# A fused AdaLN block (minGRU attention, grouped FFN) on 8 cores: another order of the front, split work moved to GpSimd, and another order of the own groups and the tail

## The chip, the cores and the metric

The kernel runs on one Trainium2 chip, one program on all 8 cores, without communication between them. Time is device microseconds of the slowest core. Engines: TensorE (PE), VectorE (DVE), ScalarE (ACT), GpSimd (POOL), SyncE (SP, which issues the loads).

## The reference

One transformer-like layer over x of 4 x 1024 tokens x 128 features; c gives six modulation vectors per batch (two shifts, two scales, two gates; a gate's magnitude is at least 0.25).

```
mod = silu(c) @ wmod                      # sa, ca, ga, sb, cb, gb
h   = layernorm(x)*(1+ca) + sa
xin = silu(h@W1 + b1); skip = silu(h@W2 + b2)          # 128 -> 512
z   = sigmoid(xin@Wz + bz); ht = xin@Wh + bh           # 512 -> 512
hs[t] = (1-z)*hs[t-1] + z*ht                           # scan over the tokens
x   = x + ga * ((skip + hs)@Wo + bo)
h   = layernorm(x)*(1+cb) + sb
xa  = (layernorm(h)*g + b) @ attn_w + attn_b + h       # feed-forward part
y   = gelu(xa@w1[e] + b1[e]) @ w2[e] + b2[e]           # expert e fixed by the block of 256 tokens
out = x + gb * gelu(y@next_w + next_b)
```

## The kernel before

**Split of the work.** Each core owns 512 tokens of one batch (half a batch row of 1024) and writes their output. The scan needs what lies before them, so each core also runs the 512 tokens ahead of its own (the "front", zeros for the first half), but only as far as the scan's last state. Tokens lie in tiles of 128: tiles 0 to 3 are the front, 4 to 7 the core's own. The own tokens are worked in three parts: part 0 is 256 tokens, parts 1 and 2 are 128 each. `GROUPS` are the front (group 0, 512 columns) and the three parts (groups 1 to 3). Features of width 512 are four planes of 128 (j).

**Products.** A float32 product is made from three f16 products that accumulate in a PSUM bank: high weight times high input, low weight times high input, high weight times low input. High parts (`w_hi`, `xm_hi`, `xin_hi`, `s_hi`) are a rounded copy, weights scaled by 64; low parts (`w_lo`, `xm_lo`, ...) are the difference, made by DVE or POOL with two inputs. In the tail a few products are plain float32.

**Order.** The code is one hand-written instruction list for each engine, with semaphores between them; an engine runs its list strictly in order. A wait at the head of an engine's list therefore holds all behind it. There are eight PSUM banks, so a plane's product often has to wait until another engine has read what was in its bank (`s_a`, `s_b`, `s_xin`, `s_skip` count those reads).

**The front on each engine.**
- SP loads lead (columns and front tiles), wmod1, w1, wz in four pieces, own tiles, w2, mid (modulation weights, attention weight wa, next weight wn), wh in two pieces, rows, wo and the experts' weights.
- DVE makes the layer norm's statistics (`norm1_stats`) in sets of two tiles (`X_SETS`), POOL the power -0.5 (`rsqrt`), DVE the normalised tiles n1 (`normalised1`). PE transposes them (`transpose_n1`), in turns of 2, 2 and 4 tiles. From the transposed bank ACT makes xm_hi (`turned1_high`), DVE xm (`turned1_full`) and xm_lo (`turned1_low`).
- PE then makes four xin planes of the front (`front_planes_high`, `front_planes_low`), ACT their silu twice (xin_hi and xin), DVE xin_lo (`front_low`).
- `gate_front(i)` is block i of the product with wz for the front: eight matmuls with xin_hi, then four with xin_lo, into banks 4 to 7; after block 3 the gate planes are complete. Between the blocks lie the modulation rows and the transposes of the own tiles.
- After block 3 come `own_planes` (w1 on the own tokens; the four banks' readers must be done), `skip_planes` (w2), and `hidden_front` (wh on the front, four planes). `keep_busy` are matmuls on zeros.
- ACT splits w2, wh, and later up0, up1 and wo; POOL splits w1 and wz; DVE makes all low parts.

**Gates and scan.** `gate_planes` on ACT makes z and a = 1-z from a gate plane by sigmoid, `driven` on DVE makes bb = z*ht from a hidden plane, `scanned` is the scan (`tensor_tensor_scan`), `summed` adds the skip into s32, `mixed_high` (ACT) and `mixed_low` (POOL or DVE) split it. PE's list for the own parts is: the four wz planes of group 1, its four wh planes; the four wz planes of group 2, wh planes 0 and 1, the output product of part 0 (`output_block(0, j)`), wh planes 2 and 3; group 3's wz and wh planes; the output product of part 1, and so on. A wz plane of group 3 may start once `driven(2, j)` has read the bank:

```
                else:
                    pe.wait_ge(s_b, J * (grp - 1) + j + 1)
```

**Tail, for each part.** `residual1` adds x; `stats2`, `moments2`, `variance2`, `centred2`, `modulated2` make h2; `stats3` to `variance3` are the second norm; POOL's `rsqrt` and `biased` serve them. PE transposes h2 (`turn_h2`), multiplies with wa (`attention`), DVE's `attended` makes xa, PE transposes it (`attention_turn`), ACT and DVE split it (`attended_high`, `attended_low`), PE multiplies with the expert's up weight (`expand_high`, `expand_low`), ACT's Gelu is `expanded`, PE multiplies with the folded weight (`contract`; `fold` makes down times next), ACT's last Gelu is `next_gelu`, DVE's `residual2` makes the result, which SP and ACT store.

## Time and profile before

| what | us |
|---|---|
| median of 3 runs | 82.73 (82.62 to 82.81) |
| the profiled execution | 82.41 |
| its span on the slowest core (core 1) | 80.9 |
| spans of the 8 cores | 79.2 to 80.9 |
| TensorE busy | 73.7 (91%) |
| VectorE busy | 56.3 (70%) |
| ScalarE busy | 46.4 (57%) |
| GpSimd busy | 23.2 (29%) |

A span runs from the first to the last instruction of a core; the execution's time includes some 1.5 us around it. Lengths of neighbouring instructions on an engine overlap a little, as the next one starts while the one before it drains; the pace from start to start is what counts in a row of them.

### The profile page before, as it was taken

What the parts mean: (1) busy time and instruction counts of PE and PEld (TensorE: products, weight loads), DVE (VectorE), ACT (ScalarE), POOL (GpSimd) and SP (SyncE); (2) the same over time, 40 slices, a digit from 0 to 9 for tenths busy, and PEclk for the clock granted to TensorE, in tenths of its full rate; (3) what the DMA queues carried; (4) which work ended last, traced back from release to release, by engine and by line L of the source; (5) the groups of instructions that cost most, each with busy time, mean ns of one, the idle gap of its engine ahead of it and who ended that gap; (6) DMA issues with size and microseconds to landing.
All of it is one profiled execution on the core that took longest, in us unless ns stands there. A gap on an engine that the chain in (4) does not pass through costs nothing.

```text
span 80.9 us, 2040 instructions; the slowest of 8 cores (79.2 to 80.9 us)
## 1 busy us (share of the span) xinstructions
PE 73.7 (91%) x602; PEld 51.3 (63%) x602; DVE 56.3 (70%) x159; ACT 46.4 (57%) x104; POOL 23.2 (29%) x41
## 2 busy tenths in 40 slices
PE   0999459999999999999999999999999999989950
PEld 0363324446464444454468898999999999669940
DVE  2077773979969987019999908998899998752330
ACT  3312226996330899999954740378357812884940
POOL 5015363950300000992000000335426602740000
PEclk9999999999999999999999999999999999999999
DMA  0747899987541000000000000000000000000022
GB/s 0 227 122 161 225 366 326 253 262 173 202 188 44 0 0 4 0 0 0 0 8 0 0 0 0 0 4 8 0 0 12 0 0 0 0 12 0 4 69 61
DMA packets 3035, 5.52 MB, mean 68 GB/s; under 512 B 336, under 2 KB 976, under 8 KB 3024
## 3 DMA queue, kind: packets, MB, share of 16 engines
q1 hardware_dynamic: 2880, 5.33, 22.7%
q8 instruction: 5, 0.08, 0.4%
q10 hardware_dynamic: 144, 0.07, 0.3%
q14 instruction: 6, 0.05, 0.2%
HBM read 5.13 MB, written 0.26 MB: 67 GB/s over the span
## 4 chain that ended last, share of the span: by engine, by line
PE 82%; DMA 8%; DVE 2%; issue 2%; ACT 1%; SPq 1%; POOL 1%; DVEq 0%; ACTq 0%; POOLq 0%
PE bank L872 15%; PE bank L873 15%; PE bank L876 15%; PE bank L938 9%; DMA w_raw<-w 8%; PE bank L1085 5%; PE bank L942 4%; PE bank L1071 2%; PE bank L1004 2%; PE bank L1032 2%; PE bank L1001 1%; PE bank L1057 1%; PE bank L905 1%; PE bank L1065 1%; PE bank L1058 1%
## 5 line engine op out<-in xcount | busy, mean ns | idle before, releaser
L876 PE MATMUL bank<-xin_lo,wh_hi 128*128 128x128 f16 (+2 forms) x64 | 15.9, 272 | 0.0
L872 PE MATMUL bank<-xin_hi,wh_hi 128*128 128x128 f16 (+2 forms) x64 | 15.9, 272 | 0.0
L873 PE MATMUL bank<-xin_hi,wh_lo 128*128 128x128 f16 (+2 forms) x64 | 15.9, 272 | 0.0
L599 DVE SCALAR_TENSOR_TENSOR bb<-bank,bh,z 128x128 f32<-128x128 f32 (+2 forms) x16 | 7.4, 465 | 6.2 <-ACT z L422 4.2
L307 POOL TENSOR_TENSOR rstd<-var_eps,minus_half 128x2 f32<-128x2 f32 (+1 forms) x10 | 6.6, 661 | 12.9 <-DVE var_eps L553 12.9
L422 ACT ACTIVATE z<-bank,lead_sb 128x128 f32<-128x128 f32 (+2 forms) x16 | 7.5, 472 | 4.3 <-PE bank L876 4.2
L872 PE MATMUL bank<-xin_hi,wz_hi 128*128 128x128 f16 (+1 forms) x48 | 9.8, 237 | 0.0
L876 PE MATMUL bank<-xin_lo,wz_hi 128*128 128x128 f16 (+1 forms) x48 | 9.8, 237 | 0.0
L873 PE MATMUL bank<-xin_hi,wz_lo 128*128 128x128 f16 (+1 forms) x48 | 9.8, 237 | 0.0
L319 POOL TENSOR_TENSOR s_lo<-wh_raw,s_hi 128x256 f16<-128x256 f32 (+1 forms) x7 | 4.4, 622 | 18.2 <-ACT s_hi L435 18.2
L313 POOL TENSOR_TENSOR xin_lo<-hs,xin_hi 128x512 f16<-128x512 f32 x4 | 4.5, 1158 | 11.6 <-ACT xin_hi L412 11.6
L881 PE MATMUL bank<-zeros 128*128 128x512 f16 x14 | 6.1, 581 | 1.9 <-DVE zeros L742 1.9
L876 PEld LDWEIGHTS bank<-xin_lo,wh_hi 128*128 128x128 f16 x64 | 6.3, 98 | 2.1
L424 ACT ACTIVATE a<-bank,minus_bz 128x128 f32<-128x128 f32 (+2 forms) x16 | 7.6, 473 | 0.0
L873 PEld LDWEIGHTS bank<-xin_hi,wh_lo 128*128 128x128 f16 x64 | 6.3, 98 | 2.0
L872 PEld LDWEIGHTS bank<-xin_hi,wh_hi 128*128 128x128 f16 x64 | 6.3, 98 | 2.0
L435 ACT ACTIVATE s_hi<-wh_raw 128x256 f16<-128x256 f32 (+1 forms) x8 | 2.9, 363 | 6.4 <-DVE wh_raw L625 6.4
L938 PE MATMUL bank<-xin_hi,wz_hi 128*128 128x512 f16 x16 | 6.1, 379 | 0.0
L938 PE MATMUL bank<-xin_hi,wz_lo 128*128 128x512 f16 x16 | 6.1, 379 | 0.0
L617 DVE TENSOR_TENSOR_SCAN hs<-a,bb 128x512 f32<-128x512 f32 x4 | 4.9, 1225 | 0.7 <-DVE bb L599 0.7
L625 DVE SCALAR_TENSOR_TENSOR wh_raw<-hs,skip 128x128 f32<-128x128 f32 (+1 forms) x12 | 4.8, 410 | 0.3 <-DVE hs L617 0.2
L389 ACT ACTIVATE xm_hi<-bank,shift,scale 128x256 f16<-128x256 f32 (+1 forms) x3 | 1.9, 635 | 5.4 <-PE bank L886 5.4
(140 smaller groups left out, 178.2 us busy)
## 6 DMA issues: line engine op xcount, KB each, us to landing
wz_raw<-wz SPq DMA_DIRECT2D x4, 256.0 KB, 7.3
wh_raw<-wh SPq DMA_DIRECT2D x2, 512.0 KB, 10.0
w_raw<-w SPq DMA_DIRECT2D x2, 256.0 KB, 6.6
up_raw<-up SPq DMA_DIRECT2D x2, 256.0 KB, 13.1
dn_raw<-dn SPq DMA_DIRECT2D x2, 256.0 KB, 12.9
mid_sb<-mid SPq DMA_DIRECT2D x1, 384.0 KB, 8.7
lead_sb<-lead SPq DMA_DIRECT2D x1, 271.5 KB, 3.3
lead_sb<-own SPq DMA_DIRECT2D x1, 256.0 KB, 7.0
```

The costliest lines, as they stand in the source:

```text
L307: nc.gpsimd.tensor_tensor(rstd[n][:, at], var_eps[n][:, at], minus_half[:, 0:len(tiles)], ALU.pow).then_inc(s_rstd[n], 1)
L313: nc.gpsimd.tensor_tensor(xin_lo[:, j, N:], xin_plane(1, j), xin_hi[:, j, N:], ALU.subtract).then_inc(s_xin_lo1, 1)
L422: nc.scalar.activation(z[:, j, at], gate_bank(grp, j), ACT.Sigmoid, scale=UNSCALE, bias=cols[:, C_BZ + j:C_BZ + j + 1]).then_inc(s_z, 1)
L424: nc.scalar.activation(a[:, j, at], gate_bank(grp, j), ACT.Sigmoid, scale=-UNSCALE, bias=minus_bz[:, j:j + 1]).then_inc(s_a, 1)
L599: nc.vector.scalar_tensor_tensor(out=bb[:, j, at], in0=hidden_bank(grp, j), scalar=bh64[:, j:j + 1], in1=z[:, j, at], op0=ALU.add, op1=ALU ...
L617: nc.vector.tensor_tensor_scan(hs[:, j, GROUPS[grp]], a[:, j, at], bb[:, j, at], state, ALU.mult, ALU.add).then_inc(s_scan, 1)
L625: nc.vector.scalar_tensor_tensor(out=out[:, j, part_cols(p)], in0=hs[:, j, GROUPS[p + 1]], scalar=UNSCALE, in1=skip[:, j, part_cols(p)], o ...
L872: nc.tensor.matmul(psum, w_hi[n][:, block, w_cols], v_hi, start=first, stop=False)
L873: nc.tensor.matmul(psum, w_lo[n][:, block, w_cols], v_hi, start=False, stop=False)
L876: return nc.tensor.matmul(psum, w_hi[n][:, block, w_cols], v_lo, start=False, stop=final)
L881: nc.tensor.matmul(psum[:], zeros[:, 0:P], zeros[:], start=True, stop=True)
L938: nc.tensor.matmul(bank[4 + j][:], w["wz"][:, i, plane(j)], xin_hi[:, i, 0:N], start=i == 0 and w is w_hi, stop=False)
```

## The change

In words:
- The statistics of the own tiles are made in one set of four (`X_SETS`); their n1 is made by POOL, no longer by DVE.
- ACT makes xm beside xm_hi for the front's two turns. All transposes of the front stand before the first front product. The low-part products of w1 are four with w_lo, then four with xm_lo.
- High parts of w2, wh, up0, up1 and wo are made by POOL instead of ACT; POOL makes wz block 0, then the two broadcasts, then blocks 1 and 2, and block 3 behind n1 and w2.
- PE's own and skip products stand before the front's last wz block. The own product runs w_hi and w_lo for all four planes, then xm_lo for all four. The transposes of the own tiles stand inside block 2.
- The next-bias product moves from the tail into `mean_of_attention`, and the fourth hidden plane waits for its reader.
- Group 1: wz and wh planes in turn. Group 2: the whole output product of part 0 stands between its wz planes and its four wh planes.
- New order of DVE, ACT, POOL and PE in groups 1 to 3 and in the tail: on DVE `residual1(0)`, `stats2(0)`, `centred2(0)` and `modulated2(0)` stand earlier against `driven(2, 2)` and `driven(2, 3)`, and `stats2(2)` stands ahead of `attended(0)`.
- The last part's contract uses bank 7, and its wait for the first Gelu is gone.

```diff
-X_SETS = (range(0, 2), range(2, 4), range(4, 6), range(6, 8))
+X_SETS = (range(0, 2), range(2, 4), range(4, 8))
...
-        down_bank = (bank[0], bank[4], bank[0])
+        down_bank = (bank[0], bank[4], bank[7])
...
+            def split_hi_whole(n, source=None):
+                nc.gpsimd.tensor_scalar(w_hi[n][:], (source or raw[n])[:], WSCALE, 1.0, ALU.mult, ALU.mult).then_inc(s_w_hi[n], 1)
...
+            def normalised1(k):
...
+                pool.wait_ge(s_rstd[1], k + 1)
+                for i in X_SETS[k]:
+                    nc.gpsimd.tensor_scalar(n1[:, i], x_all[:, i], mean_var[1][:, i, 0:1], rstd[1][:, i:i + 1],
+                                            ALU.subtract, ALU.mult).then_inc(s_n1, 1)
...
-            split_hi("wz", range(J))
+            split_hi("wz", range(1))
...
+            split_hi("wz", range(1, 3))
             rsqrt(1, 2, X_SETS[2])
-            rsqrt(1, 3, X_SETS[3])
+            normalised1(2)
+            pool.wait_ge(s_raw["w2"][0], 16)
+            split_hi_whole("w2")
+            split_hi("wz", range(3, J))
+            for i in range(J):
+                pool.wait_ge(s_raw["wh"][i // 2], 16)
+                nc.gpsimd.tensor_scalar(w_hi["wh"][:, i], raw["wh"][:, i], WSCALE, 1.0, ALU.mult, ALU.mult
+                                        ).then_inc(s_w_hi["wh"], 1)
             own_low()
+            for n in ("up0", "up1"):
+                pool.wait_ge(s_raw[n][0], 16)
+                split_hi_whole(n)
+            pool.wait_ge(s_wo_gated, 1)
+            split_hi_whole("wo", wo_gated)
...
+            def turned1_full(k):
+                act.wait_ge(s_n1T_psum, k + 1)
+                nc.scalar.activation(xm[:, turn_cols(k)], turned1_bank[k], ACT.Identity, scale=scale1[:],
+                                     bias=shift1[:]).then_inc(s_xm, 1)
...
             for k in range(2):
                 turned1_high(k)
+                turned1_full(k)
             front_planes()
-            split_hi("w2")
-            hidden_weight_high()
             turned1_high(2)
...
-            gate_planes(1)
+            gate_planes(1, range(2))
             mixed_high(0, 0)
+            gate_planes(1, (2,))
             mixed_high(0, 1)
+            gate_planes(1, (3,))
+            mixed_high(0, 2)
             gate_planes(2, (0,))
-            mixed_high(0, 2)
-            gate_planes(2, range(1, 3))
             mixed_high(0, 3)
-            gate_planes(2, (3,))
+            gate_planes(2, range(1, J))
...
             driven(2, 0)
+            residual1(0)
             scanned(2, 0)
+            stats2(0)
             driven(2, 1)
+            moments2(0)
             summed(1, 0)
             scanned(2, 1)
-            summed(1, 1)
-            residual1(0)
-            stats2(0)
-            driven(2, 2)
-            moments2(0)
-            driven(2, 3)
-            scanned(2, 2)
             variance2(0)
             centred2(0)
+            driven(2, 2)
+            summed(1, 1)
+            scanned(2, 2)
+            modulated2(0)
+            driven(2, 3)
             summed(1, 2)
             scanned(2, 3)
-            modulated2(0)
+            stats3(0)
             summed(1, 3)
-            stats3(0)
             mixed_low(1, 1)
...
             variance2(1)
+            stats2(2)
             centred2(1)
-            next_bias_column()
+            moments2(2)
+            variance2(2)
+            modulated2(1)
             attended(0)
-            stats2(2)
-            modulated2(1)
-            moments2(2)
+            centred2(2)
+            modulated2(2)
             stats3(1)
-            variance2(2)
-            centred2(2)
+            stats3(2)
             moments3(1)
+            moments3(2)
+            variance3(1)
+            variance3(2)
             attended_low(0)
...
             def own_planes():
                 free = ((s_xin, 1), (s_ab, 1), (s_rows, 1), (s_xm, 3))
-                pe.wait_ge(s_ab, 1)
                 pe.wait_ge(s_xm_hi, 3)
                 for j in range(J):
                     pe.wait_ge(*free[j])
-                    product(bank[j][:], "w1", 0, plane(j), xm_hi[:, N:], xm_lo[:, N:], True, True,
-                            low=(s_xm_lo, 3)).then_inc(s_xin_psum, 1)
+                    for w in (w_hi, w_lo):
+                        nc.tensor.matmul(bank[j][:], w["w1"][:, 0, plane(j)], xm_hi[:, N:], start=w is w_hi, stop=False)
+                pe.wait_ge(s_xm_lo, 3)
+                for j in range(J):
+                    nc.tensor.matmul(bank[j][:], w_hi["w1"][:, 0, plane(j)], xm_lo[:, N:], start=False, stop=True
+                                     ).then_inc(s_xin_psum, 1)
...
             transpose_n1(0)
             keep_busy(bank[0], 1)
+            transpose_n1(1)
+            keep_busy(bank[0], 1)
             front_planes_high(0)
-            transpose_n1(1)
-            keep_busy(bank[6], 2)
+            keep_busy(bank[6], 1)
             front_planes_high(1)
             front_planes_low()
...
             modulation_rows()
             shift_through_attention()
-            gate_front(2)
+            gate_front_high(2)
             pe.wait_ge(s_xin, J)
             transpose_n1(2)
-            gate_front(3)
+            gate_front_low(2)
             own_planes()
             skip_planes()
+            gate_front_high(3)
+            gate_front_low(3)
             hidden_front()
             for j in range(J):
                 gate_plane(1, j)
-            for j in range(J):
                 hidden_plane(1, j)
             for j in range(J):
                 gate_plane(2, j)
-            for j in range(2):
-                hidden_plane(2, j)
             for j in range(J):
                 output_block(0, j)
-            for j in range(2, 4):
+            for j in range(J):
                 hidden_plane(2, j)
...
             fold(1, range(2))
+            fold(1, range(2, J))
             attention_turn(0)
-            fold(1, range(2, 3))
             turn_h2(1)
-            fold(1, range(3, J))
             expand_high(0, 0)
             expand_low(0, 0)
             attention(1)
+            turn_h2(2)
             expand_high(0, 1)
             expand_low(0, 1)
-            turn_h2(2)
+            attention(2)
             attention_turn(1)
-            attention(2)
             contract(0, range(1))
...
```

## Rows read from the trace of the kernel before

**Rows 1.** The page, parts 1 and 4: busy us by engine; the chain's shares.

```profile
PE 73.7 (91%) x602; PEld 51.3 (63%) x602; DVE 56.3 (70%) x159; ACT 46.4 (57%) x104; POOL 23.2 (29%) x41
...
PE 82%; DMA 8%; DVE 2%; issue 2%; ACT 1%; SPq 1%; POOL 1%; DVEq 0%; ACTq 0%; POOLq 0%
```

**Rows 2.** Table of stretches, core 1: start:end, length, busy us by engine.

```profile
12.30:30.88 18.58, 18.57 (x89) 9.11 (x90) 15.48 (x42) 12.48 (x21) 4.66 (x6) 1.00 0.52 155
30.88:41.46 10.58, 10.58 (x51) 4.98 (x50) 5.91 (x12) 10.55 (x19) 4.50 (x4) 1.00 0.01 2
41.46:51.94 10.48, 10.48 (x97) 9.29 (x96) 8.14 (x14) 3.90 (x10) 0.67 (x1) 1.00 0.00 0
51.94:63.95 12.01, 12.01 (x218) 12.01 (x215) 11.34 (x38) 7.85 (x24) 5.59 (x10) 1.00 0.02 4
63.95:80.90 16.95, 13.77 (x124) 11.86 (x121) 8.93 (x38) 8.47 (x26) 3.42 (x7) 1.00 0.06 17
```

**Rows 3.** Chain that ended last, front: start us, length us, what.

```profile
1.97 6.10 DMA w_raw<-w
...
13.98 1.73 PE bank L938 x8
```

**Rows 4.** Timeline, ScalarE, core 1, front: start us, length us, what.

```profile
10.06 0.56 ACT L389 ACTIVATE xm_hi<-bank,shift,scale 128x256 f16<-128x256 f32 x1 [1.57 <-PE bank L886]
12.78 0.69 ACT L396 ACTIVATE xin_hi<-bank,lead_sb 128x512 f16<-128x512 f32 x1 [2.16 <-PE bank L905]
...
23.38 0.78 ACT L389 ACTIVATE xm_hi<-bank,shift,scale 128x512 f16<-128x512 f32 x1 [2.48 <-PE bank L886]
26.61 2.63 ACT L401 ACTIVATE hs<-bank,lead_sb 128x512 f32<-128x512 f32 x4 [2.46 <-PE bank L876]
```

**Rows 5.** Timelines of VectorE and GpSimd, core 1; last row GpSimd, core 0.

```profile
14.15 1.08 DVE L589 TENSOR_TENSOR xin_lo<-xin,xin_hi 128x512 f16<-128x512 f32 x1 [1.39 <-ACT xin L396]
...
18.44 0.68 DVE L589 TENSOR_TENSOR xin_lo<-xin,xin_hi 128x512 f16<-128x512 f32 x1
...
10.64 1.25 POOL L300 TENSOR_SCALAR wz_hi<-wz_raw 128x512 f16<-128x512 f32 x2 [1.78 <-DMA wz_raw<-wz]
...
14.68 1.32 POOL L333 TENSOR_SCALAR silu_wide<-ones,silu_c 128x128 f32<-128x128 f32 x1
15.98 0.79 POOL L333 TENSOR_SCALAR lb_wide<-ones,lead_sb 128x128 f32<-128x128 f32 x1
...
15.85 0.37 POOL L333 TENSOR_SCALAR lb_wide<-ones,lead_sb 128x128 f32<-128x128 f32 x1
```

**Rows 6.** Timelines of TensorE and VectorE, core 1, 48 to 63 us.

```profile
48.01 0.27 PE L872 MATMUL bank<-xin_hi,wh_hi 128*128 128x256 f16 x1
...
54.62 0.22 PE L872 MATMUL bank<-xin_hi,wh_hi 128*128 128x128 f16 x1
...
55.96 0.28 PE L1004 MATMUL bank<-wo_hi,s_hi 128*128 128x128 f16 x2
...
48.43 0.48 DVE L599 SCALAR_TENSOR_TENSOR bb<-bank,bh,z 128x256 f32<-128x256 f32 x1 [1.93 <-PE bank L876]
...
55.58 0.35 DVE L599 SCALAR_TENSOR_TENSOR bb<-bank,bh,z 128x128 f32<-128x128 f32 x1
...
59.17 0.32 DVE L599 SCALAR_TENSOR_TENSOR bb<-bank,bh,z 128x128 f32<-128x128 f32 x1
...
62.88 0.31 DVE L599 SCALAR_TENSOR_TENSOR bb<-bank,bh,z 128x128 f32<-128x128 f32 x1
```

**Rows 7.** Timelines of VectorE, TensorE and ScalarE, core 1, tail.

```profile
68.24 0.29 DVE L542 BATCH_NORM_STATS2 stats<-bank 128x6 f32<-128x128 f32 x1
...
69.50 0.39 DVE L686 SCALAR_TENSOR_TENSOR xa_lo<-bank,xa_hi 128x256 f16<-128x256 f32 x1
...
71.22 0.27 PE L1024 MATMUL bank<-ident,h 128*128 128x128 f32 x1
...
78.09 0.37 ACT L463 ACTIVATE g<-bank,next_bias 128x128 f32<-128x128 f32 x1 [0.63 <-PE bank L1085]
```

107 lines of the change are left out of this document (42 added, 65 removed).

## The prediction, made before the change was run

> **What bounds the kernel now.** I read the busy line of the page first: TensorE (PE) is busy 91% of the span, VectorE (DVE) 70%, and the chain that ended last is mostly PE [rows 1]. Then the table of stretches on core 1, the slowest, which says where that holds [rows 2]. From 12.3 to 63.95 us PE never pauses: 18.57 of 18.58, 10.58 of 10.58, 10.48 of 10.48, 12.01 of 12.01 us. Only the first 12.3 us and the last 16.95 us (PE busy 13.77) contain waits. DVE is at 11.34 of 12.01 us in the fourth stretch, so there it is a second bound, hidden only because PE is never behind it. So a new front can gain only what PE waits before 12.3 us. A new order in the middle gains nothing on PE by itself; it can open new waits there, and it can shape the tail.
>
> All prices below are from core 1; the sum is made against its span of 80.9 us.
>
> **The front, up to the first hidden plane** (PE starts it at 30.88, the end of the first stretch of [rows 2]). The start stays bound by the transfer of w1, which lands at 8.07 [rows 3], so the first front matmuls stay where they are, near 9.15. Behind them the second half of x now comes earlier. Its transposes no longer stand behind those matmuls, and ScalarE (ACT) makes both xm_hi and xm of a half, so xm_hi of the second half, at 10.06 before [rows 4], starts near 8.85 and xm of it ends near 9.85. The four w1_lo products can start at 10.25 (w1_lo is ready at 10.1), the four products with xm_lo at 11.1, and ACT's first xin_hi at 11.6 instead of 12.78 [rows 4]. That ends near 12.3, and the first wz block starts at 12.4 instead of 13.82 (13.98 as the chain counts it [rows 3]): 1.4 us gained.
>
> What this must cover: PE's work from there to the hidden planes is unchanged, four wz blocks of 2.59 (8 matmuls in 1.73 [rows 3], so 4 more in 0.86), 2.59 each for the own and skip products, 1.5 for rows and transposes; 17.05 in all. Without waits it would end at 29.45. But four waits appear:
> - Own tiles' n1. It moves to POOL, behind the rsqrt; the statistics of four tiles in one set end near 17.0, rsqrt near 17.8. POOL's price for 128x128 with a pointer scalar is 0.37 alone (core 0), 0.79 and 1.32 beside DVE [rows 5]. Bounds for four: 1.5 and 5.3 us. DVE has two two-input operations until 18.8, so I take two tiles at 0.8 and two at 0.37: ready at 20.2, and PE reaches the transposes at 20.4. No wait; at 5.3 it would be 2.7 us.
> - xm_hi of the own tiles takes 0.78 [rows 4]. Before, wz block 3 (2.59) covered it; now only the xm_lo-type products of block 2 (0.86) do. ACT starts near 21.1 and ends 21.9; PE is free at 21.7: 0.35 with the semaphore.
> - Their xm (0.81 on DVE) and xm_lo (0.69): ready 23.6, 24.0 beside POOL, against PE at 23.8: 0 to 0.35, I take 0.2.
> - The own products now stop all four planes in a last round. ACT's first own plane (0.69, four in 2.63 [rows 4]) therefore ends near 25.0 while PE finished issuing at 24.8, and the skip product needs its bank: 0.4.
>
> Sum 0.95 of the gain of 1.4 is given back: the hidden planes start at 30.5 instead of 30.88, **-0.4** (bounds -1.4 and +2.3). w2_lo, wz_lo(3) and wh_lo end near 24.8, 25.6 and 28.3, ahead of their use. POOL's six further high parts (w2, wz block 3, wh, 0.62 each [rows 5]) end near 24.5, the later up and wo parts wait for nothing that hurries. Beside POOL a two-input DVE operation took 1.08 instead of about 0.68 [rows 5]; seven such meetings make 2.8 us, which lies under the 4 us by which wh_lo is early.
>
> By the Trainium skill, SBUF — State Buffer, "Who interferes with whom", the one of the two that starts second is blocked for the whole of the other instruction, and that speaks against moving these jobs to POOL. The trace shows about 0.4 of POOL's 0.62, so not the whole in each meeting; by the full block xm_lo would be 0.2 later and the forecast 84.8.
>
> **Hidden planes and group 1.** The next-bias product (two small fp32 matmuls) moves from the tail into the middle: **+0.24** there; what the tail loses by it is in the tail's sum. ACT, freed of the five splits ahead of its own planes, gives z about 2 us earlier, so DVE starts its first driven plane near 33.6. That only lengthens DVE's idle time, because PE makes a plane per 2.59 us. The wait of the fourth plane for next_bias (ready near 36.5) is long met at 38.8. Group 1 in turn (wz, wh, wz, wh) is again 10.48 of PE [rows 2]; each wait on a and b is met by over 1 us. It ends at 51.8.
>
> **Groups 2 and 3: the step that decides.** Before, PE went on with the hidden planes 0 and 1 of group 2 at 54.62, then the output product at 55.96 [rows 6]. DVE's driven(2,0) came at 55.58, straight behind summed(0,3) and with no idle time ahead of it [rows 6]. Now all four output blocks (1.34) come first. In the new order the last low part s_lo of block 3 (scan 0.75, sum, ACT 0.42, POOL 0.67 in a row) ends near 55.6, so the blocks wait **+0.2**. Hidden plane (2,0) starts near 56.0 and ends 0.67 later. From the last matmuls of such a plane to DVE takes 0.42 (next plane at 48.01, DVE at 48.43 [rows 6]), so driven(2,0) starts at 57.05 instead of 55.58. DVE is done with summed(0,3) at 54.35: 2.7 us idle in an engine that was the second bound. residual1(0) can't fill them, as it is queued behind driven(2,0).
>
> From there DVE's queue, by start-to-start paces of the same operations: driven 0.25, residual1 0.34, scan 0.40 (after 0.1 to 0.2 for the product), stats 0.41, driven 0.25, moments 0.2, sum 0.22, scan 0.40, variance and centred 0.57, driven(2,2) at +3.3; its own 0.25, sum 0.21, scan 0.40, modulated 0.73 bring driven(2,3) to +4.65, at 61.7. Before it stood at +3.6 (59.17 less 55.58 [rows 6]): residual1 and the whole of centred and modulated are now ahead of it. PE's gate planes (3,2) and (3,3) need those two for their banks. PE is there at 60.0 and 60.65; they are free near 60.5 and 62.15: **+1.5**. Behind PE, ACT's sigmoids of group 3, the Gelu table and everything later are late too. PE ends group 3 at 65.5 instead of 63.95. Bounds: +0.5 if DVE runs 1 us ahead of my paces, +2.0 if POOL disturbs it; the queue of the same operations to driven(3,0) took 7.3 us (62.88 less 55.58 [rows 6]) and I count 6.9, so I keep 1.5.
>
> **Tail.** From 65.5 PE does output(1), transposes, residual, output(2), folds and attention(0) in 3.25 us. Part 2's statistics now stand ahead of attended(0). They wait for output(2), at 69.05, before 68.24 [rows 7]; the xa_lo of part 0, 69.50 before [rows 7], falls to 72.5, behind eight DVE operations that follow attended(0). PE's expand of part 0 waits for it, and the transpose of h2's last tile, 71.22 before [rows 7], stands behind that: 73.2. From there the chain (attention(2), attended(2), expand, contract) has the length of before, so the last Gelu is at 80.0 instead of 78.09 [rows 7]. Tail 17.3 against 16.95: **+0.35** (bounds -0.9, if part 2's earlier statistics count in full, and +1).
>
> **Sum.** -0.4 + 0.24 + 0.2 + 1.5 + 0.35 = +1.9: span 82.8. The profiled execution itself took 82.41 (1.5 around its span), so 84.3; the median of the runs is 0.3 above it, 82.73, so the median after is **84.6 us**.
>
> **Rivals.**
> - The DVE keeps up (faster): with the two waits for b gone, -0.4 + 0.24 + 0.2 in the middle and -0.9 in the tail, 81.9. For it: DVE's work is the same in amount, and before it had 0.67 us in hand over the stretch. Against: hidden(2,0) itself comes 1.5 us later. It decides for faster if driven(2,3) is done by 60.6 instead of 62.0. Chance 0.22.
> - The front keeps its 1.4 (no wait for own or skip): +0.9, 83.6. For it: each of its waits is under 0.45 us, near my error. Chance 0.14.
> - POOL pays 1.32 for each n1 tile: PE waits 2.7 at the own transposes; 84.6 + 2.7 = 87.3. Chance 0.07.
> - All cancels out: a part of the waits for b is gone and the tail gains a little, 82.7. Chance 0.07.
> - The forecast, 84.6, own range 83.9 to 85.4: chance 0.50.
>
> A measurement of this kernel can't tell under about 0.2% (0.17 us) from no change. Faster is the first rival, 0.22; same the cancelling one, 0.07; slower the rest, 0.71. The range 81.8 to 85.8 leaves out the POOL rival and about half of the faster one, 0.17; cases of both signs are in it, and 83.9 to 85.4 is the forecast's own.
>
> **What would show it.** Right: PE's first wz block near 12.4 and the first hidden plane near 30.5, with waits of 0.3 to 0.4 before own and skip products; driven(2,0) near 57 after 2.7 us idle on DVE; PE waiting about 1.5 us for DVE's bb at the wz planes of group 3; the last h2 transpose near 73. Wrong: PE busy without a pause to the end of group 3, or a wait of over 1 us for n1. The forecast falls if DVE's queue of group 2 runs over a microsecond faster than the paces above, or if the new tail order saves what the middle loses.

## The result and the profile after

The changed kernel takes 89.26 us (88.81 to 90.41) against 82.68 (82.47 to 82.81) for the kernel before on the same chip: a ratio of 1.0759, 95% interval 1.0712 to 1.0806. The forecast was 84.6. The ratio, here and below, is of the fast executions of both kernels, so it is not quite the ratio of the medians. The profiled execution took 89.05 us. Spans and granted clocks of three of the cores:

```profile
core 0: 85.7 us, clock 1.000
...
core 2: 87.5 us, clock 0.980
core 3: 87.1 us, clock 0.980
```

Core 2 is the slowest. Its page has these lines beside [rows 1]: TensorE does the same work plus waits, and the chain runs through PE for 51% of the span instead of 82%.

```profile
PE 77.2 (88%) x602; PEld 51.7 (59%) x602; DVE 59.6 (68%) x152; ACT 41.9 (48%) x98; POOL 30.8 (35%) x52
...
PEclk9999999999999999999999999999999999659999
...
PE 51%; DVE 20%; issue 12%; POOL 5%; DMA 4%; ACT 3%; DVEq 1%; POOLq 0%; ACTq 0%
```

The table of stretches, core 2, cut where the same work begins and ends. The columns are start:end, length, busy us of PE, PEld, DVE, ACT and POOL with their instruction counts, the granted clock, the DMA share and GB/s. From top to bottom: first wz block to first hidden plane; hidden planes; group 1; groups 2 and 3; tail:

```profile
12.93:32.41 19.48, 17.93 (x83) 8.23 (x84) 14.44 (x35) 10.70 (x19) 9.73 (x13) 1.00 0.49 159
32.41:43.12 10.71, 10.71 (x53) 5.12 (x52) 10.26 (x14) 6.91 (x12) 6.04 (x7) 1.00 0.01 2
43.12:53.60 10.48, 10.48 (x97) 9.30 (x95) 9.04 (x15) 3.85 (x10) 1.14 (x2) 1.00 0.00 0
53.60:67.50 13.90, 12.78 (x219) 12.15 (x217) 10.43 (x35) 7.56 (x24) 5.04 (x9) 1.00 0.01 3
67.50:87.50 20.00, 15.30 (x121) 12.53 (x118) 9.38 (x37) 8.01 (x26) 3.14 (x6) 0.91 0.05 15
```

Before, on core 1, the first wz block began at 13.82 and the tail at 64.00 ([rows 2] cuts at 12.30 and 63.95), so the same stretches were 17.06, 10.58, 22.54 (groups 1 to 3 together) and 16.9 long. The span grew by 6.6 us: -0.9 at the start, +2.4 in the front, +0.1 in the hidden planes, +1.8 in the groups, +3.1 in the tail. The groups and the tail have nearly the same length on all eight cores (groups 24.30 to 24.38, tail 18.8 to 18.9), except core 2's tail of 20.0. Core 3, at the same mean clock, lost its time in the start: its first wz block began at 14.10.

**Start.** On the median core the first wz block began at 12.56 after and 12.75 before, a gain of 0.2 where the forecast had 1.4. The new order does shorten the way from the first product to the first wz block, from 4.4 to 3.3 us. But it puts all transposes ahead of the first product, and so that product now waits for the second pair of normalised tiles: on the median core it starts at 9.25 instead of 8.39. On core 1, from which the gain was read, the weight w had landed late and the first product stood at 9.15 anyway. TensorE's first product with w, core 2, before and after:

```profile
8.31 0.60 PE L895 MATMUL bank<-xm_hi,w_hi 128*128 128x256 f16 x4 [0.59 <-ACT xm_hi L389]
...
9.57 0.60 PE L904 MATMUL bank<-xm_hi,w_hi 128*128 128x256 f16 x4
```

**Front.** TensorE's timeline, core 2, at the instructions with idle time ahead of them (in the brackets), then GpSimd's:

```profile
21.68 0.30 PE L895 MATMUL bank<-ident,n 128*128 128x128 f32 x1 [0.37 <-POOL n L310]
22.45 0.30 PE L895 MATMUL bank<-ident,n 128*128 128x128 f32 x1 [0.48 <-POOL n L310]
23.88 0.38 PE L923 MATMUL bank<-xm_hi,w_hi 128*128 128x512 f16 x1 [0.26 <-ACT xm_hi L403]
25.92 1.02 PE L926 MATMUL bank<-xm_lo,w_hi 128*128 128x512 f16 x4 [0.15 <-DVE xm_lo L599]
27.23 0.38 PE L881 MATMUL bank<-xm_hi,w_hi 128*128 128x512 f16 x1 [0.28 <-ACT hs L420]
...
17.61 1.36 POOL L317 TENSOR_TENSOR rstd<-var_eps,minus_half 128x4 f32<-128x4 f32 x1 [2.36 <-DVE var_eps L566]
19.16 3.15 POOL L310 TENSOR_SCALAR n<-lead_sb,mean_var,rstd 128x128 f32<-128x128 f32 x4 [0.19 <-POOL rstd L317]
```

By starts and paces (as in the prediction, a wait is the start less what the pace of the products before it would give) PE waits 1.23 us for n1, 0.43 for xm_hi, 0.31 for xm_lo, 0.45 for hs: the last three close to the 0.35, 0.2 and 0.4 foreseen. For n1 no wait was foreseen. The forecast had n1 ready at 20.2; it was ready at 22.3. Of these 2.1 us, 0.8 are the price of the tiles: GpSimd takes 0.78 us for each, the last two with VectorE idle, so 0.37 was not its price for this form (two pointer scalars, that is, scalars read from memory, one value for each partition; the 0.37 of [rows 5] has one). The other 1.3 us are a later begin, 19.2 instead of 17.8: the power function takes 1.36 us for four columns, where it took 0.70 for two, and the statistics end 0.5 later, as does all of core 2, TensorE too.

**Middle.** TensorE and VectorE:

```profile
62.77 0.22 PE L881 MATMUL bank<-xin_hi,wz_hi 128*128 128x128 f16 x1 [0.35 <-DVE bb L613]
64.15 0.22 PE L881 MATMUL bank<-xin_hi,wz_hi 128*128 128x128 f16 x1 [0.55 <-DVE bb L613]
...
59.19 0.35 DVE L613 SCALAR_TENSOR_TENSOR bb<-bank,bh,z 128x128 f32<-128x128 f32 x1 [2.61 <-PE bank L885]
...
63.66 0.35 DVE L613 SCALAR_TENSOR_TENSOR bb<-bank,bh,z 128x128 f32<-128x128 f32 x1
```

driven(2,0) follows 2.61 us of idle time (forecast 2.7), driven(2,3) comes 4.47 behind it (forecast 4.65, 3.6 before [rows 6]), and PE waits for bb at exactly the two gate planes named, 0.51 and 0.70 us, so 1.2 where 1.5 was forecast. Ahead of them it waits 0.28 us for s_lo (forecast 0.2) and 0.27 for a(1,3), the gate of group 1's last plane, which was not foreseen.

**Tail.** VectorE, TensorE and ScalarE, core 2:

```profile
72.38 0.60 DVE L693 SCALAR_TENSOR_TENSOR xa<-bank,rstd,h_biased 128x128 f32<-128x128 f32 x2
...
74.59 0.42 DVE L700 SCALAR_TENSOR_TENSOR xa_lo<-bank,xa_hi 128x256 f16<-128x256 f32 x1
...
74.20 0.27 PE L1074 MATMUL bank<-xa_hi,up_hi 128*128 128x256 f16 x1 [0.65 <-ACT xa_hi L462]
75.16 0.53 PE L1082 MATMUL bank<-xa_lo,up_hi 128*128 128x256 f16 x2 [0.37 <-DVE xa_lo L700]
...
75.95 0.42 PE L1041 MATMUL bank<-ident,h 128*128 128x128 f32 x1
76.17 0.42 PE L1074 MATMUL bank<-xa_hi,up_hi 128*128 128x256 f16 x1
...
84.74 0.37 ACT L482 ACTIVATE g<-bank,next_bias 128x128 f32<-128x128 f32 x1 [0.64 <-PE bank L1100]
```

The clock behind it (the column before the last two):

```profile
75.00:78.50 3.50, 3.34 (x15) 2.81 (x16) 0.68 (x3) 1.29 (x5) 0.66 (x2) 0.54 0.03 7
```

xa_lo of part 0 starts 7.09 us into the tail (before, 5.50: [rows 7] less 64.00), as forecast. Right behind the idle stretches of 0.46, 0.65 and 0.37 us TensorE's granted clock falls: it is 0.54 from 75.0 to 78.5, near its lower level, and a 256-wide product has a pace of 0.21 us instead of 0.11. Core 0 has the same waits at a clock of 1.00, a tail of 18.85 and a pace of 0.11. So on core 2 the fall costs 1.15 us. The slowest core of a run is often one with such a fall, here or in the start: over the four executions the mean clock of 13 of 32 cores was below 0.99.

**A collision that was not foreseen.** VectorE, core 2:

```profile
32.00 1.25 DVE L746 TENSOR_TENSOR rows_sb<-rows_sb,gates 128x128 f32<-128x128 f32 x1
33.35 4.01 DVE L749 TENSOR_TENSOR xg<-lead_sb,rows_sb 128x128 f32<-128x128 f32 x4
```

Four gated x planes take 4.01 us; on core 0 before they took 0.90. GpSimd's own_low ran beside them, 4.79 us for four. The two engines went nearly in turn: a VectorE operation, 0.2 us apart alone, came every 1.0 us, a GpSimd one every 1.2 us. This is the full block of the Trainium skill, SBUF — State Buffer, "Who interferes with whom", and the trace agrees with it here, more than the prediction had allowed.

### The profile page after: what moved, and what is told of

It is laid out like the page before. It is cut to its first block, busy times and chain, and to the rows that moved or that the text cites. A ratio compares the mean times of both kernels' runs of the same rounds, so it can differ in the third digit from the quotient of the medians.

```text
span 87.5 us, 2032 instructions; the slowest of 8 cores (85.1 to 87.5 us)
## 1 busy us (share of the span) xinstructions
PE 77.2 (88%) x602; PEld 51.7 (59%) x602; DVE 59.6 (68%) x152; ACT 41.9 (48%) x98; POOL 30.8 (35%) x52
## 4 chain that ended last, share of the span: by engine, by line
PE 51%; DVE 20%; issue 12%; POOL 5%; DMA 4%; ACT 3%; DVEq 1%; POOLq 0%; ACTq 0%
PE bank L881 11%; PE bank L885 10%; PE bank L882 10%; PE bank L1100 4%; DMA lead_sb<-lead 4%; DVE stats L555 3%; POOL rstd L317 2%; DVE mean_var L560 2%; POOL n L310 2%; PE bank L952 2%; DVE bb L613 2%; PE bank L1082 2%; DVE xin_lo L603 1%; DVE xm_lo L599 1%; DVE var_eps L566 1%
## 5 line engine op out<-in xcount | busy, mean ns | idle before, releaser
L317 POOL TENSOR_TENSOR rstd<-var_eps,minus_half 128x2 f32<-128x2 f32 (+2 forms) x9 | 6.6, 737 | 11.6 <-DVE var_eps L566 11.6
L881 PEld LDWEIGHTS bank<-xin_hi,wz_hi 128*128 128x128 f16 x48 | 4.7, 98 | 1.8 <-issue 1.5
```

The costliest lines, as they stand in the source:

```text
L317: nc.gpsimd.tensor_tensor(rstd[n][:, at], var_eps[n][:, at], minus_half[:, 0:len(tiles)], ALU.pow).then_inc(s_rstd[n], 1)
L881: nc.tensor.matmul(psum, w_hi[n][:, block, w_cols], v_hi, start=first, stop=False)
```

## The experiments

In each, "the front" is the stretch from first wz block to first hidden plane (17.07 before, 19.38 after, medians of the eight cores), "groups" that from group 1 to the last product of group 3 (22.54 before, 24.36 after), "tail" the rest (16.9 before, 18.85 after at full clock). Each experiment ran beside the kernel before, which took 82.20 to 82.73 us there, and its ratio is against that. But the executions of one kernel spread by over 1 us, because some of its cores fall to the lower clock. So an edit is judged first by the stretch that it touches, in the profiled execution, and by the time second.

### Is the collision on the gated planes the cause? (xg_clear)

```diff
+            pool.wait_ge(s_xg, PT)
             own_low()
```

> The changed kernel, with one more wait: GpSimd begins the own group's low parts only when the gated x planes of the first group are written, so that its two-input operations no longer lie beside VectorE's. My theory (each of the two engines' two-input operations waits for the other's): the four gated planes, 4.01 us beside own_low, take 0.9 us again, driven(0, 0) comes some 3 us sooner than 37.9, while own_low starts about 3 us later; the span itself gains only what hidden planes or driven products wait for, and since TensorE goes on with hidden planes meanwhile, I expect 88.6 to 89.4, no change to 0.6 us faster. Rival A (the late gated planes are the cause of most of the 6.6 us, because everything that VectorE does later comes late): 85.5 to 87. Rival B (own_low is itself what the path waits for, since mixed values of the first group need it): slower, 90 to 91.

Measured: 88.73 us, ratio 1.0784 (1.0721 to 1.0846), against 1.0759 for the changed kernel: no difference. The collision is gone, and nothing moved (core 2):

```profile
32.01 0.90 DVE L750 TENSOR_TENSOR xg<-lead_sb,rows_sb 128x128 f32<-128x128 f32 x4
...
42.75:67.08 24.33, 23.04 (x314) 21.47 (x313) 18.39 (x49) 11.40 (x33) 6.16 (x10) 1.00 0.01 2
67.08:85.90 18.82, 14.06 (x121) 11.57 (x118) 9.38 (x37) 7.96 (x26) 3.13 (x6) 1.00 0.05 16
```

The most striking row of the profile after, 3 us lost on VectorE, costs 0.05 us of the groups: it lies under hidden planes. Rival A falls.

### Normalised values back on VectorE (n1_dve)

```diff
             rsqrt(1, 2, X_SETS[2])
-            normalised1(2)
...
             for j in range(2, J):
                 front_low(j)
+            normalised1(2)
```

> The changed kernel with the own tiles' normalised values made by VectorE again, behind the low parts of the front. On GpSimd the four took 3.15 us (0.78 each) from 19.16 and ended at 22.3. My theory: on VectorE they take about 1.3 us (0.31 to 0.37 each) from about 20.0, end near 21.3 and save the wait of TensorE for them, up to 1.2 us: 88.0 to 88.6. Rival (the own group's high parts on ScalarE and the low parts on VectorE are equally late, so the wait moves on to them): 89.0 to 89.5.

Measured: 87.75 us, 1.0639 (1.0571 to 1.0706). The front fell from 19.38 to 18.4 us (medians of the cores), a gain of 1.0, near the 1.23 that TensorE had waited. xm_lo no longer met GpSimd either (0.69 instead of 1.12 us), and its wait went too. The time lies below the range expected. The groups took 24.15, 0.2 less, but the tail 19.2, 0.35 more, so the stretches give 0.9 and the rest is within the spread.

### Second group's order back (group2)

```diff
-            for j in range(J):
-                output_block(0, j)
-            for j in range(J):
-                hidden_plane(2, j)
+            for j in range(2):
+                hidden_plane(2, j)
+            for j in range(J):
+                output_block(0, j)
+            for j in range(2, 4):
+                hidden_plane(2, j)
```

Beside it, the gate planes (2,0) to (2,2) stand together on ScalarE again, and VectorE has its order of before from driven(2,0) to mixed_low(1,1).

> The changed kernel with the second group's hidden planes, output blocks and gate planes in the order of before (on TensorE two hidden planes, four output blocks, two hidden planes; VectorE's and ScalarE's orders with them). My theory (TensorE's waits of 0.27, 0.28, 0.51 and 0.70 us there are for a(1,3), s_lo and the biases that this order brings too late): 1.5 to 1.8 us less, 87.4 to 87.8. Rival (VectorE is late by the gated planes and stays late whatever the order): 0 to 0.5 us less, 88.8 to 89.3.

Measured: 87.41 us, 1.0574 (1.0495 to 1.0652). The groups, core 1:

```profile
42.24:65.04 22.80, 22.70 (x313) 21.39 (x312) 19.28 (x50) 11.37 (x33) 6.33 (x10) 1.00 0.01 2
```

1.57 of the 1.83 us are gone: the step that the prediction called decisive held in place and mechanism, and nearly in size. The edit puts back three engines' orders at once, so it does not tell their shares.

### The tail's orders back, all and in parts (tail_old, tail_xa, tail_pe_act, tail_dve_pool)

All four engines' orders of before:

> The changed kernel with the tail of before on all four engines, from the fold of the second group's first products on. The tail took 20.0 us (67.50 to 87.5) against 16.95. My theory (half of the 3.05 is the new order's own: attention of tile 2 behind expand(0), so the last tile's chain starts later; the rest a fall of TensorE's clock that the idle stretch behind turn_h2(2) brings): with the old order both go, 86.2 to 86.9. Rival A (the order costs nothing, the clock alone does, and it falls as well in the old order): 88.8 to 89.3. Rival B (the tail is late because what it needs of VectorE is late from earlier on): 88.0 to 88.7.

```profile
66.53:83.50 16.97, 13.60 (x121) 11.63 (x118) 8.97 (x37) 8.29 (x26) 3.06 (x6) 1.00 0.06 17
```

Measured: 86.34 us, 1.0410 (1.0343 to 1.0478). The tail is 16.97 us on core 0 and at most 17.01 on the others: the whole 1.9 us is order, and rival B (late from earlier on) falls. No core's tail was lengthened by the clock.

VectorE's attended(0) and attended_low(0) alone:

```diff
             centred2(1)
+            attended(0)
             moments2(2)
             variance2(2)
             modulated2(1)
-            attended(0)
             centred2(2)
+            attended_low(0)
             modulated2(2)
...
-            attended_low(0)
```

> The changed kernel with one edit in the tail, on VectorE alone: attended(0) right behind centred2(1), and attended_low(0) ahead of modulated2(2), as before; the orders of the other engines stay new. My theory (the tail waits for xa of tile 0: attention_turn(0), 0.46 us, then 0.65 and 0.37 us at expand(0)): the first expansion comes 0.6 to 1.0 us sooner behind the last output block than the 6.70 us of the changed kernel, and the tail takes 17.9 to 18.3 instead of 18.85 us: 88.3 to 88.7. Rival A (half the tail's price is TensorE's order, the last tile's turn and attention behind both expansions of tile 0): the first expansion sooner, the end the same, 89.0 to 89.4. Rival B (all of it is this edit): 87.2 to 87.6.

Measured: 87.23 us, 1.0577 (1.0497 to 1.0657). The first expansion came 0.7 us sooner, the tail took 18.5 us, 0.35 less, short of the 0.55 to 0.95 expected. The time fell by more, 1.5 to 2 us; only 2 of 32 cores were below a clock of 0.99 here, which can be the reason.

TensorE's and ScalarE's tail orders back, then the complement, VectorE's and GpSimd's (in the latter, summed(2,j) behind residual1(1), tile 2's statistics behind attended(0), biased(1) ahead of rsqrt(2,2)):

> The changed kernel with the tail orders of before on TensorE and ScalarE; VectorE's and GpSimd's stay new. With all four old the tail took 16.95 us, with all new 18.85, with attended(0) alone put back on VectorE 18.5. My theory (most of the 1.9 us is TensorE's order: turn_h2(2) and the last tile's attention lie behind the first tile's expansion, and with VectorE's late xa in front they come late for the tile that ends the kernel): 17.2 to 17.9 us, 86.9 to 87.6. Rival (VectorE's order holds it all, since xa of tile 0 still comes 0.65 us late and everything behind it waits in turn): 18.4 to 19.0, 88.4 to 89.2.

> The changed kernel with the tail orders of before on VectorE and GpSimd; TensorE's and ScalarE's stay new: the complement of the run whose tail stayed at 18.8 us. If the tail's 1.9 us are VectorE's order alone, as that run says, the tail takes 16.8 to 17.3 us, 86.0 to 86.8. Rival (either new order by itself costs most of it, because each waits for the other's tile order): 18.0 to 18.8, 87.5 to 89.

The tails, core 3 of the first and core 2 of the second, each in a fence of its own, with the last h2 transpose and the last Gelu:

```profile
67.12:85.90 18.78, 14.16 (x121) 11.70 (x118) 9.30 (x37) 8.23 (x26) 3.13 (x6) 1.00 0.05 16
...
75.98 0.27 PE L1043 MATMUL bank<-ident,h 128*128 128x128 f32 x1
...
83.15 0.37 ACT L482 ACTIVATE g<-bank,next_bias 128x128 f32<-128x128 f32 x1 [0.64 <-PE bank L1102]
```

```profile
66.67:84.10 17.43, 13.54 (x122) 11.40 (x118) 9.07 (x37) 7.91 (x26) 3.05 (x6) 1.00 0.06 17
...
73.49 0.27 PE L1041 MATMUL bank<-ident,h 128*128 128x128 f32 x1
...
81.30 0.37 ACT L482 ACTIVATE g<-bank,next_bias 128x128 f32<-128x128 f32 x1 [0.63 <-PE bank L1100]
```

Measured: 89.20 us, 1.0762 (1.0705 to 1.0819), and 87.81 us, 1.0495 (1.0410 to 1.0579). TensorE's order alone gains nothing; VectorE's and GpSimd's give 1.42 of the 1.9 us back; the other 0.46 takes both. My theory of TensorE's order fell. (87.81 lies above the time expected, as some cores fell to the lower clock or began late; the tail at 17.4 is just above its range.)

The last tile shows what each order does. Take its tail in two pieces, cut at the transpose of its h2. Medians of the eight cores, us:

| kernel | to the last h2 transpose | from it to the last Gelu | tail |
|---|---|---|---|
| before | 7.22 | 6.87 | 16.9 |
| changed | 8.20 | 7.86 | 18.85 |
| all four orders of before | 7.19 | 7.02 | 17.0 |
| attended(0) and its low part back | 7.03 | 8.66 | 18.5 |
| TensorE's and ScalarE's back | 8.86 | 7.17 | 18.8 |
| VectorE's and GpSimd's back | 6.82 | 7.80 | 17.4 |

So the new order of VectorE and GpSimd brings the transpose 1.4 to 1.7 us later (8.20 against 6.82, 8.86 against 7.19): VectorE runs its queue strictly in order, and part 2's statistics, which need the last output block, stand ahead of what the attention of parts 0 and 1 needs. With attended(0) alone put back the transpose is early, but TensorE then stands 0.64 us for the xa of part 1, which is queued behind the same statistics. The new order of TensorE brings the transpose 0.4 to 0.7 us earlier and makes the way behind it 0.7 to 0.8 us longer, as four products of part 0's contract and two transposes now stand behind the last part's expansion: from there to the last product it takes 3.6 us instead of 2.5. The two nearly cancel.

### The fall of the clock in the tail (tail_warm)

```diff
             turn_h2(1)
+            pe.wait_ge(s_x1, 2)
+            keep_busy(bank[0], 3)
             expand_high(0, 0)
```

> The changed kernel with three more warm-up products (128x512, 0.22 us each) in TensorE's idle stretch of 0.65 us ahead of the first expansion; nothing else. My theory (on some cores the granted clock falls right behind the idle stretches before expand(0), and that costs the slowest core 1.15 us: tail 20.0 instead of 18.85): with the stretch filled no core's tail goes above 19, the products themselves cost 0 to 0.1, 88.1 to 88.5. Rival (the fall has another cause, such as the stretch of narrow f32 products ahead of it): the tail still takes 20.0 on some cores, 89.1 to 89.5.

Measured: 88.62 us, 1.0734 (1.0659 to 1.0810). All eight tails took 18.80 to 18.89, none 20.0; over four executions 3 of 32 cores were below 0.99, against 13 of 32. That speaks for the idle stretch as what brings the fall, though some cores never fell with it unfilled, and all counts are of four executions. The time itself doesn't resolve from the changed kernel's: the profiled run's slowest core (clock 0.98) had its fall in the start instead, first wz block at 14.03.

### The front alone (front_only, front_xg)

The new front with the orders of before in group 1, group 2 and tail:

> The changed kernel with the orders of before in the first group, the second group and the tail: what is left is the new front (start, own and skip products ahead of the last wz block, GpSimd's high parts and normalised values). My theory (the parts add up: 1.6 us were the second group's order, 1.9 the tail's, some 2.2 the front's): the tail takes 16.9 us and the two groups 22.8, the first hidden plane stays near 31.9 on the median core, and the run takes 85.0 to 85.5 us. The 0.25 us that the groups still took above 22.54 with the second group's old order are then either the first group's new order (gone here) or the late gated planes (still here). Rival (the front's delay is taken up by waits that these orders had anyway): 83.5 to 84.5.

```profile
12.67:32.13 19.46, 17.92 (x83) 8.20 (x83) 14.45 (x35) 10.68 (x19) 10.12 (x13) 1.00 0.47 157
42.85:66.06 23.21, 22.74 (x313) 21.30 (x312) 19.28 (x49) 11.34 (x33) 5.95 (x10) 1.00 0.01 2
66.06:83.30 17.24, 13.48 (x121) 11.57 (x118) 9.41 (x38) 8.65 (x26) 3.37 (x7) 1.00 0.06 17
```

Measured: 85.88 us, 1.0393 (1.0316 to 1.0469), above the 85.0 to 85.5 expected. The parts nearly add up, but with group 1's old order the groups took 23.21, more than the 22.80 with its new one, and the tail 17.3 instead of 16.9. TensorE waits 0.62 us there for a(2,0), at the first hidden plane of group 2, and 0.5 in the tail for bb. On ScalarE a(2,0) stands behind mixed_high(0,2) in this kernel, ahead of it before; that one place was not put back. Are late gated planes behind it? The same kernel with the wait of the first experiment:

> The new front with the old orders behind it (the run in which the two groups took 23.21 us against 22.54 before, and the tail 17.31 against 16.9), and with GpSimd's own_low held until the gated x planes are written. My theory (these 0.67 and 0.4 us come of the gated planes' 4.0 us on VectorE, for the first driven product begins 3 us later against the same TensorE): 22.5 to 22.7 and 16.9 us, 84.6 to 85.2 against 85.9. Rival A (they come of the front's late weights and low parts): still 23.2 and 17.3, 85.7 to 86.1. Rival B (own_low, 3 us later, delays the mixed values): 24 and more, 86.5 to 88.

Measured: 85.62 us, 1.0398 (1.0333 to 1.0464), groups 23.22, tail 17.3: rival A. My theory fell; the gated planes cost nothing here either.

### The rest of the front (block3_back, front_three)

The last wz block ahead of the own product again:

```diff
             gate_front_low(2)
+            gate_front_high(3)
+            gate_front_low(3)
             own_planes()
             skip_planes()
-            gate_front_high(3)
-            gate_front_low(3)
...
```

> The changed kernel with the last wz block of the front back ahead of the own product (its planes split earlier too, by GpSimd behind those of blocks 1 and 2, by VectorE ahead of xm); all else as changed, GpSimd's normalised values too. The front from its first wz block to its first hidden plane took 19.0 to 19.5 us in the changed kernel, 17.06 before, and 18.0 to 18.4 with the normalised values on VectorE. My theory (the rest above 17.06 is TensorE's waits for xm_hi, 0.43, xm_lo, 0.31 on most cores, and hs, 0.45, which the 2.6 us of the last block had hidden before): 18.1 to 18.3 us, so 1.0 to 1.2 us less, 87.8 to 88.3. Rival (the order costs nothing, ScalarE and GpSimd are late by the same amount whatever stands between): 19.0 to 19.5 us still, 89.0 to 89.4.

Measured: 88.93 us, 1.0823 (1.0756 to 1.0890); the front 19.2 to 19.6 us on seven cores: a miss, and no gain, nearly as the rival has it. The waits for xm_hi and xm_lo went, but TensorE now stood for n1 longer (2.1 us on core 0, 1.05 in the changed kernel), and again for hs. The hidden planes took 11.18 instead of 10.72 as well. Core 0:

```profile
21.44 0.30 PE L894 MATMUL bank<-ident,n 128*128 128x128 f32 x1 [0.58 <-POOL n L310]
22.21 0.30 PE L894 MATMUL bank<-ident,n 128*128 128x128 f32 x1 [0.48 <-POOL n L310]
22.99 0.30 PE L894 MATMUL bank<-ident,n 128*128 128x128 f32 x1 [0.47 <-POOL n L310]
29.61 0.38 PE L880 MATMUL bank<-xm_hi,w_hi 128*128 128x512 f16 x1 [0.28 <-ACT hs L419]
```

The early splits of block 3 are in the way of n1: VectorE's statistics end 0.66 us later than on core 0 of the changed kernel, and GpSimd's four tiles take 3.61 instead of 3.15, with VectorE's early wz_lo beside them. So this edit does not tell what the order of the products alone costs. Then three parts together, of which the last is shown: this, the values on VectorE, and the own product plane by plane:

```diff
-                    for w in (w_hi, w_lo):
-                        nc.tensor.matmul(bank[j][:], w["w1"][:, 0, plane(j)], xm_hi[:, N:], ...)
+                    product(bank[j][:], "w1", 0, plane(j), xm_hi[:, N:], xm_lo[:, N:], True, True,
+                            low=(s_xm_lo, 3)).then_inc(s_xin_psum, 1)
```

> The changed kernel with three parts of the front undone together: normalised values on VectorE, the last wz block ahead of the own product, and the own product plane by plane (three products each) instead of all high ones ahead of the products with xm_lo. GpSimd's high parts of w2 and wh, and the start, stay new. My theory (the front's 19.0 to 19.5 us against 17.06 are: 1.03 the values on GpSimd, as measured with them back; the wait for xm_hi, 0.43; and the wait for hs, 0.45, which comes of the own product's inner order, for its first plane is finished at its ninth product instead of its third): 17.1 to 17.3 us, 87.0 to 87.5. Rival (the high parts of w2 and wh on GpSimd, which delay w2_lo and wh_lo on VectorE, hold the front too): 17.6 to 18.5, 87.7 to 88.5.

Measured: 87.95 us, 1.0616 (1.0574 to 1.0658). The waits for xm_hi, xm_lo and hs are gone on all eight cores; core 7 has none left:

```profile
12.00:29.18 17.18, 17.18 (x83) 8.31 (x84) 15.42 (x41) 8.96 (x15) 6.84 (x9) 1.00 0.61 204
```

But the other seven took 17.5 to 18.3, the median core 17.92. That lies in the rival's range, as does the time. On six cores TensorE waits for wz_lo (0.20 to 0.33 us idle), on five of them also for n from VectorE (0.24 to 0.28 each time). So of the front's 2.3 us, 1.5 came back on the median core, and nearly all only on core 7. The values on GpSimd cost 1.0; the three waits of the new order measured 1.19 but their removal gave only 0.5 more, as new waits took their place. What the other 0.85 us hang on (GpSimd's high parts, which the rival names, or when transfers land) is not shown.

### The start alone, and a version that beats both (start_only, start_warm, start_hold, hold_tail)

The kernel before with the new start:

> The kernel before with the new start alone: ScalarE makes xm beside xm_hi, both transposes go ahead of the first product, and the products with xm_lo come in one run behind those with w_lo. My theory (in the traces the first wz block began 3.3 us behind the first product in the changed kernel, 4.3 to 4.7 before): about 1.0 us faster from there on, 81.3 to 81.9 against 82.6. Rival (the transfer of w and wz, not the products, sets when the wz blocks run: the first wz block began at 12.75 before and at 12.56 after on the median core): 82.2 to 82.6.

Measured: 82.61 us, 0.9988 (0.9936 to 1.0041): no gain. The first wz block came at 11.8 to 12.6 on seven cores (12.28 on the median one, 12.75 before), but at 14.52 on core 4, whose clock fell behind waits for n (0.57 from 9 to 13 us, a mix of its two levels):

```profile
7.00:9.00 2.00, 1.08 (x4) 0.44 (x4) 1.60 (x4) 0.93 (x2) 1.96 (x3) 1.00 0.91 193
9.00:13.00 4.00, 3.77 (x15) 2.08 (x15) 2.13 (x5) 1.11 (x3) 0.62 (x2) 0.57 0.98 253
...
7.93 1.16 DVE L580 TENSOR_SCALAR n<-lead_sb,mean_var,rstd 128x128 f32<-128x128 f32 x2 [0.40 <-POOL rstd L307]
```

Five more warm-up products, two of them ahead of the first transposes:

```diff
-            keep_busy(bank[0], 3)
+            keep_busy(bank[0], 5)
...
```

> The kernel before with the new start, and five more warm-up products (128x512, 0.22 us each) in it: two ahead of the first transposes, one behind each pair of transposes and one behind the first product. Without them the new start alone ran 82.61 against 82.48: seven cores began the first wz block at 11.8 to 12.6, one at 14.5, behind a stretch with the granted clock at 0.54 to 0.6 from 9 to 13 us. My theory (the fall of the clock on one core or another eats the new start's gain of 0.5 us): with the waits filled no core begins it later than 13.0, 81.2 to 82.0. Rival (the fall comes as often, or the added products cost what they save): 82.3 to 82.9.

Measured: 82.95 us, 1.0002 (0.9953 to 1.0052). No core showed a granted clock below 0.99 in twelve executions, and still two cores began at 14.4 and 14.7: there the warm-up products themselves ran at 0.42 us each, with the granted clock at 1.00 in the row (core 1):

```profile
6.50 2.29 PE L886 MATMUL bank<-zeros 128*128 128x512 f16 x5
...
7.00:9.00 2.00, 2.00 (x7) 0.93 (x6) 1.44 (x4) 0.08 (x1) 1.40 (x2) 1.00 0.97 178
```

The theory, that filling the waits is enough, fell.

The second pair of normalised tiles on the late core above took 1.16 us beside GpSimd's w_hi; alone a pair takes 0.60. Keeping them apart:

```diff
+            pool.wait_ge(s_n1, 4)
             split_hi("w1", range(1))
```

> The kernel before with the new start, and GpSimd's high part of the first weight held until the four normalised tiles are made. On the cores that began the first wz block at 13.9 to 14.5 instead of 12.3, VectorE's second pair of normalised tiles took 1.15 to 1.39 us (0.9 elsewhere) where GpSimd's high part of w lay beside it, TensorE waited 0.45 to 0.66 us for it, and its clock fell to half for some 4 us. My theory (this collision starts it): the high part lands at the same time on most cores, no core begins later than 13.2, and the kernel takes 81.2 to 81.9 against 82.4. Rival (the wait for the transfers starts it, or the held high part is itself late): no change or slower, 82.3 to 83.2.

Measured: 82.39 us against 82.73, ratio 0.9946 (0.9913 to 0.9980): faster by some 0.5%, a small gain but clear of the interval, and the only version that beats the kernel before. Core 4, VectorE, then GpSimd:

```profile
7.50 0.60 DVE L581 TENSOR_SCALAR n<-lead_sb,mean_var,rstd 128x128 f32<-128x128 f32 x2 [0.40 <-POOL rstd L307]
...
8.34 0.62 POOL L300 TENSOR_SCALAR w_hi<-w_raw 128x512 f16<-128x512 f32 x1 [0.95 <-DVE n L581]
```

In the profiled run no core began later than 13.1, though the median one began at 12.68, no sooner than before, as the split and with it the first product come later. In 5 of 12 executions some core's clock still fell to 0.979, with spans of 81.2 to 81.7: 6 of 96 cores, against 24 of 136 in the kernel before on the same chip. So 82.39 stays above the range expected and in the rival's, and the fall is rarer, not prevented. What share of the 0.5% is the collision and what the new start isn't shown, as no run has the held split alone. With the changed kernel's tail on TensorE and ScalarE on top:

> The kernel before with the new start and GpSimd's high part of w held (0.9946 of the time before), and on top the changed kernel's tail orders on TensorE and ScalarE, with VectorE and GpSimd as before. If TensorE's new tail order is free, and shorter by its fewer waits between the first tile's products: a tail of 16.6 to 17.1 us and 81.8 to 82.4, at or a little below the run without it. Rival (the last tile's turn lies later and costs what it always did): a tail of 17.5 and more, 82.8 to 83.5.

Measured: 82.93 us, 1.0057 (1.0024 to 1.0089), tail 17.7 us against 17.15: TensorE's new order does cost 0.6 us where VectorE's is the old one, as the 0.46 above says, and both lie in the rival's range. The last Gelu comes 7.92 us behind the last h2 transpose here, 6.87 without the new order.

## Why the prediction was wrong, step by step

- **What bounds the kernel**: right. The loss came from new waits of TensorE and, on the slowest core, 1.15 us from its clock.
- **Start, 1.4 us gained**: mis-sized. "The first front matmuls stay where they are, near 9.15" held on core 1 alone, where w had landed late. On the median core the first product moved from 8.39 to 9.25, and the gain was 0.2; the slowest core after gained 0.9 on the slowest before.
- **Waits for xm_hi, xm_lo, hs, 0.95**: right in place and mechanism; 0.43, 0.31 and 0.45 measured, 1.19 in all.
- **n1 on GpSimd, "ready at 20.2 ... No wait"**: the first step that failed. The term was 0 and measured 1.23 (1.0 when undone). The price of 0.37 came from an operation with one pointer scalar; this one, with two, takes 0.78 with or without VectorE, which is 0.8 us of the delay. Nearly as much, 0.7 us, is the power function on four columns, 1.36 us. The rival that had the wait was right in its outcome, n1 late, but not in its cause, 1.32 us a tile.
- **Next-bias product, +0.24**: it cost 0.13 (10.71 against 10.58).
- **Groups, +1.7**: right, +1.84, and the old order gave 1.57 back. Within it the two waits for bb were smaller than forecast, 1.2 instead of 1.5, and a wait of 0.27 for a(1,3), put at nothing, made up for it: the closeness of the sum is in part luck.
- **Tail, +0.35**: the step that failed by most. It measured +3.1 on the slowest core. First, the chain behind the last h2 transpose "has the length of before": from there to the last Gelu it took 8.79 us against 6.87, and 7.87 on core 0 at full clock, for TensorE's new order puts part 0's contract behind the last expansion. Second, the transpose itself, forecast 7.7 us into the tail, came at 8.2 at full clock: the delay of xa_lo was seen, but not all that VectorE's new order holds back; 1.42 of the 1.9 us came back with VectorE's and GpSimd's orders. Third, the sum took the clock as constant, and its fall behind the new waits costs 1.15 us on some cores.
- **The full block between VectorE and GpSimd**, taken as "about 0.4 of POOL's 0.62": the trace of the changed kernel shows it nearly in full for short operations beside long ones. There it changed the time little, as it lay under hidden planes; the first experiment shows that.

The sum of the misses on the slowest core: start 0.5, front 1.5, tail 2.75, hidden planes -0.1 and groups +0.1: some 4.7 us, the difference between the span forecast, 82.8, and 87.5.

What stays open: why one core and not another falls to the lower clock on the same waits; the 0.85 us of the front that did not come back with three of its parts undone; and the 0.67 and 0.4 us that groups and tail took longer behind the new front.

## What to carry to other kernels

Price an operation moved to another engine by the same form of operation, operand kinds and number of columns too. Read a start's gain on the median core, not on the slowest one, and ask what the new order puts ahead of the first product. When a queue's order changes near the end, follow each tile through the engine that serves them all; here that was VectorE, and TensorE's own list only in the second place. The longest new row of a profile need not cost anything: undo it before believing it.

## What the runs showed of the hardware

- VectorE's 128x128 two-input operations (0.2 us apart alone) came 1.0 us apart beside GpSimd's 128x512 two-input ones at 1.2 us; a pair of normalised tiles went from 0.60 to 1.16 beside one GpSimd split.
- GpSimd took 0.78 us for 128x128 with two pointer scalars, 0.37 with one, 0.61 for 128x512 with immediates, 1.36 for a power of 128x4, 0.70 to 0.78 for 128x2.
- TensorE's granted clock fell to 0.54 for 3.5 us behind idle stretches of 0.46, 0.65 and 0.37 us, on some cores of a run and not on others with the same stretches. With 0.65 us of filler in one of them 3 of 32 cores were below 0.99, against 13 of 32.
- In the start of one kernel (start_warm, core 1) warm-up products took 0.42 us each, twice the usual, while the row's granted clock read 1.00.
